# Attention probabilities transposed as 64-row tiles in two PSUM banks, with a longer lead and more buffers

## What was changed

The probabilities of a step are transposed by eight instructions, each of 64 rows by 128 columns, in place of four of 128 by 128. Rows 0 to 63 land in one PSUM bank, rows 64 to 127 in another, so one step takes both banks, and TensorE waits for the copy of the step before. The transposes of the outputs go to the banks of the output itself. Scores stand nine steps behind offsets (`LEAD`), reads of the scratch are placed one slot later (`READ_AFTER`), and there are 6 buffers for offsets (4), 16 places in the scratch (8) and 10 for the bias (8). Queries of the second sequence are loaded at other slots, and outputs are stored six slots later. The waits for `rel_w`, `bias_v` and `last_v` move from the end of the first phase to their first readers. Four small tiles of the last phase now lie in the space of `offs`.

```diff
+ROW_HALVES = (slice(0, P // 2), slice(P // 2, P))
...
-LEAD = 7
-READ_AFTER = 4
+LEAD = 9
+READ_AFTER = 5
...
-R_SLOTS, RD_SLOTS, BIAS_SLOTS = 4, 8, 8
+R_SLOTS, RD_SLOTS, BIAS_SLOTS = 6, 16, 10
+IN_FLIGHT = 8
...
+O_STORE = 10
...
@@ end of the first phase, SyncE @@
-            sp.wait_ge(rel_loaded, 16 * REL_PARTS)
-            sp.wait_ge(bias_v_loaded, 16)
-            sp.wait_ge(last_loaded, 16)
...
+        turned_halves = ps_t[:, :, 0:S // 2].rearrange("p a (c l) -> p a c l", c=NT)
...
@@ attention, SyncE @@
+            queries_at = {-Q_EARLY: 0, H - Q_EARLY: 1, H - 2: 2, H + 6: 3}
...
-                        turns = r // RD_SLOTS
-                        need(sp, bias_loaded[i], 16 * (STEPS // RD_SLOTS * b + turns), STEPS // RD_SLOTS * least + turns)
+                        turns = (r - RD_SLOTS) // IN_FLIGHT + 1
+                        need(sp, bias_loaded[i], 16 * (STEPS // IN_FLIGHT * b + turns), STEPS // IN_FLIGHT * least + turns)
...
@@ attention, GpSimd @@
+                        need(pool, bias_loaded[i], 16 * (STEPS // IN_FLIGHT * b + load // IN_FLIGHT), STEPS // IN_FLIGHT * least + load // IN_FLIGHT)
...
-                    lb = w // H - 2 + w % H - 4
-                    if w % (2 * H) in (4, 5) and there(lb, first, last) and LBS * b + lb < B * LBS - 2:
+                    lb = w // H - 2 + w % H - O_STORE
+                    if w % (2 * H) in (O_STORE, O_STORE + 1) and there(lb, first, last) and LBS * b + lb < B * LBS - 2:
...
@@ attention, VectorE @@
-                        nc.vector.tensor_copy(probs_t[:, lb % 2, :, h], ps_t[:, n % 2].rearrange("p (c l) -> p c l", c=NT)).then_inc(t_copied, 1)
+                        nc.vector.tensor_copy(probs_t[:, lb % 2, :, h].rearrange("p c (a l) -> p c a l", a=2),
+                                              turned_halves.rearrange("p a c l -> p c a l")).then_inc(t_copied, 1)
...
@@ attention, TensorE @@
-                        n = turn("p", t)
                         pe.wait_ge(exp_done, STEPS * b + t + 1)
-                        turn_free(b, n, first, last, least)
+                        need(pe, t_copied, STEPS * b + t, STEPS * least + t)
                         for c in range(NT):
-                            ins = nc.tensor.transpose(ps_t[:, n % 2, c * P:(c + 1) * P], bias[:, (STEPS * b + t) % BIAS_SLOTS, c * P:(c + 1) * P], identity[:])
+                            for rows in ROW_HALVES:
+                                ins = nc.tensor.transpose(turned_halves[:, rows.start // 64, c], bias[rows, (STEPS * b + t) % BIAS_SLOTS, c * P:(c + 1) * P],
+                                                          identity[rows, rows])
                         ins.then_inc(t_psum, 1)
...
-                            ins = nc.tensor.transpose(ps_t[:, n % 2, q * P:(q + 1) * P], src, identity[:])
+                            ins = nc.tensor.transpose(ps_out[:, x, q * P:(q + 1) * P], src, identity[:])
...
-                                if q == 0:
-                                    need(pe, out_copied, LBS // 2 * b + pair, LBS // 2 * least + pair)
+                                if q < 2:
+                                    before = 2 * (pair - 1) + q
+                                    need(pe, o_ready, LBS * b + before + 1, LBS * least + before + 1)
...
+                        if first and w == 0:
+                            pe.wait_ge(shared.rel_loaded, 16 * REL_PARTS)
```

More of the change, by code:

```diff
@@ L137, in __init__ @@
         self.last_v = sb("last_v", [P, VPAD])
-        self.stored = ctx.enter_context(nc.semaphore("qk_stored1"))
+        self.rel_loaded, self.bias_v_loaded, self.last_loaded = (
+            ctx.enter_context(nc.semaphore(n)) for n in ("rel_loaded", "bias_v_loaded", "last_loaded"))
         self.q_loaded = [ctx.enter_context(nc.semaphore(f"q_loaded{lb}")) for lb in range(LBS)]
@@ L227, in project_phase @@
         zeroed, ident_ready, eps_ready, v_zeroed = sem("zeroed"), sem("ident_ready"), sem("eps_ready"), sem("v_zeroed")
-        mask_made, last_zeroed, last_loaded, fold_ready = sem("mask_made"), sem("last_zeroed"), sem("last_loaded"), sem("fold_ready")
+        mask_made, last_zeroed, fold_ready = sem("mask_made"), sem("last_zeroed"), sem("fold_ready")
         select_zeroed, select_ready = sem("select_zeroed"), sem("select_ready")
-        w_loaded, bias_loaded, bias_v_loaded = sem("w_loaded"), sem("bias_loaded"), sem("bias_v_loaded")
-        table_loaded, rel_loaded = sem("table_loaded"), sem("rel_loaded")
+        w_loaded, bias_loaded, table_loaded = sem("w_loaded"), sem("bias_loaded"), sem("table_loaded")
         x_loaded = [sem(f"x_loaded{b}") for b in range(B)]
@@ L262, in _ @@
                 src = bass.AP(io["table_v"].tensor, io["table_v"].offset + (S - 1 - U_HIGH + part * n) * DK, [[DK, P], [1, n * DK]])
-                sp.dma_start(shared.rel_w[:, part * n:(part + 1) * n].rearrange("p v d -> p (v d)"), src).then_inc(rel_loaded, 16)
-            sp.dma_start(bias_v[:], io["L0_attn_bv"].rearrange("(a n) -> a n", a=1).partition_broadcast(P)).then_inc(bias_v_loaded, 16)
+                sp.dma_start(shared.rel_w[:, part * n:(part + 1) * n].rearrange("p v d -> p (v d)"), src).then_inc(shared.rel_loaded, 16)
+            sp.dma_start(bias_v[:], io["L0_attn_bv"].rearrange("(a n) -> a n", a=1).partition_broadcast(P)).then_inc(shared.bias_v_loaded, 16)
             sp.wait_ge(last_zeroed, 1)
-            sp.dma_start(shared.last_v[:, 0:DK], io["table_v"][EXT - 1:EXT].rearrange("a d -> (a d)").partition_broadcast(P)).then_inc(last_loaded, 16)
-            sp.wait_ge(rel_loaded, 16 * REL_PARTS)
-            sp.wait_ge(bias_v_loaded, 16)
-            sp.wait_ge(last_loaded, 16)
+            sp.dma_start(shared.last_v[:, 0:DK], io["table_v"][EXT - 1:EXT].rearrange("a d -> (a d)").partition_broadcast(P)).then_inc(shared.last_loaded, 16)
         @block.gpsimd
@@ L436, in slot_work @@
     return slot, slot - LEAD, slot - LEAD - 2, slot - LAG
[L439 to L456, removed]
 VALUES_AT = {4: (0, 0), 5: (0, 1), 7: (0, 2), 8: (1, 0), 10: (0, 3), 11: (1, 1), 13: (1, 2), 14: (1, 3),
@@ L463 @@
 assert all(CH * (q + 1) <= at < H + CH * q for at, (q, c) in VALUES_AT.items()) and len(VALUES_AT) == CHUNKS * NT
[L464 to L473, removed]
 FILL = [("V", 0, 0), ("V", 0, 1), ("T", 1, 0), ("T", 1, 1), ("QK", 1, 0), ("QK", 1, 1), ("QK", 1, 2), ("QK", 1, 3), ("V", 1, 0), ("V", 1, 1)]
@@ L521, in attention_phase @@
         r_psum, r_copied = sem("r_psum"), sem("r_copied")
-        r_written = [sem(f"r_written{i}") for i in range(RD_SLOTS)]
-        bias_loaded = [sem(f"bias_loaded{i}") for i in range(RD_SLOTS)]
+        r_written = [sem(f"r_written{i}") for i in range(IN_FLIGHT)]
+        bias_loaded = [sem(f"bias_loaded{i}") for i in range(IN_FLIGHT)]
         rest_filled = sem("rest_filled")
@@ L589, in start_last_loads @@
             for done in r_written:
-                sp.wait_ge(done, 16 * B * STEPS // RD_SLOTS)
+                sp.wait_ge(done, 16 * B * STEPS // IN_FLIGHT)
             sp.dma_start(last.wo_t, io["wo_attn"]).then_inc(last.wo_loaded, 16)
@@ L634, in body @@
                     r = slot
-                    lb, k = (slot + Q_EARLY) // H, (slot + Q_EARLY) % H
                     n, unit = filled_at(slot - 2)
@@ L638, in body @@
                         store_own(unit[2])
[L639 to L643, removed]
+                    for at, lb in queries_at.items():
+                        if not first and not last and at <= slot < at + 4:
+                            if slot == at:
+                                done = H * (lb + 1) - STEPS
+                                sp.wait_ge(s_psum, STEPS * b + done)
+                            load_queries(sp, turned, shared, q_dram, batch, lb, slot - at)
                     c, n = (slot + K_EARLY) // CH, (slot + K_EARLY) % CH
@@ L650, in body @@
                     if there(r, first, last):
-                        i = r % RD_SLOTS
+                        i = r % IN_FLIGHT
                         sp.wait_ge(r_copied, STEPS * b + r + 1)
-                        turns = r // RD_SLOTS
-                        need(sp, bias_loaded[i], 16 * (STEPS // RD_SLOTS * b + turns), STEPS // RD_SLOTS * least + turns)
+                        turns = (r - RD_SLOTS) // IN_FLIGHT + 1
+                        need(sp, bias_loaded[i], 16 * (STEPS // IN_FLIGHT * b + turns), STEPS // IN_FLIGHT * least + turns)
                         n = moved(r // H) + P
-                        sp.dma_start(offset_dram[i].rearrange("(p n) -> p n", p=P)[:, 0:n], offs[:, (STEPS * b + r) % R_SLOTS, 0:n]).then_inc(r_written[i], 16)
+                        sp.dma_start(offset_dram[r % RD_SLOTS].rearrange("(p n) -> p n", p=P)[:, 0:n], offs[:, (STEPS * b + r) % R_SLOTS, 0:n]).then_inc(r_written[i], 16)
             passes(sp, body)
@@ L675, in body @@
                     if there(load, first, last):
-                        i = load % RD_SLOTS
```

(50 more changed lines are left out.)

## The program it belongs to

```python
rel_pos = jnp.arange(L)[None, :] - jnp.arange(L)[:, None] + (MAX_LEN - 1)
rel_k = relative_k[rel_pos]
rel_v = relative_v[rel_pos]
scores = jnp.einsum('bhld,bhrd->bhlr', Q, K) * scale
scores = scores + jnp.einsum('bhld,lrd->bhlr', Q, rel_k)
attn = jax.nn.softmax(scores, axis=-1)
out = jnp.einsum('bhlr,bhrd->bhld', attn, V)
out = out + jnp.einsum('bhlr,lrd->bhld', attn, rel_v)
...
x = x + attention(layernorm(x)); x = x + cross_attention(layernorm(x), ctx); x = x + ffn(layernorm(x))
```

## Where the time went without the edit

| | before |
|---|---|
| time, median of 2 runs | 470.35 us (469.31 to 471.38) |
| profiled execution: time, span of the slowest core | 469.87 us, 468.1 us |
| span of the other cores | 458.0 to 466.7 us |
| TensorE busy (share of the span) | 420.2 us (90%) |
| VectorE busy | 307.6 us (66%) |
| ScalarE busy | 265.3 us (57%) |
| GpSimd busy | 137.5 us (29%) |
| DMA moved | 94.49 MB, mean 202 GB/s |
| offsets to scratch, issue to landing | 5.8 us (median) |
| bias from scratch, issue to landing | 6.1 us (median) |

### Profiler output for the unedited kernel

One profiled execution on the slowest core, in us unless ns is written; L12 is line 12 of the kernel. 1 busy time (PEld: TensorE's weight loads), 2 busy tenths in 40 slices (PEclk: granted clock), 3 DMA queues, 4 the chain that ended last, 5 costly groups with the idle time before them and its releaser, 6 DMA issues. The chain is left out here.

```text
span 468.1 us, 11403 instructions; the slowest of 8 cores (458.0 to 468.1 us)
## 1 busy us (share of the span) xinstructions
PE 420.2 (90%) x4351; PEld 291.5 (62%) x4351; DVE 307.6 (66%) x784; ACT 265.3 (57%) x573; POOL 137.5 (29%) x193
## 2 busy tenths in 40 slices
PE   4868897999999988999999999899957969889897
PEld 4646564656667754666666667666646825476797
DVE  3752486667677854767787677676213898987782
ACT  2544786767667745778877667653005114654740
POOL 4341122222222312223233222220005724562450
PEclk9787796599999997999999999899976979999999
DMA  7955898999999999888999998983942000000002
GB/s 197 287 181 148 230 322 268 289 303 297 264 328 289 284 305 289 271 262 264 292 326 300 282 271 271 293 260 98 304 131 68 1 0 1 1 1 1 0 1 91
DMA packets 43559, 94.49 MB, mean 202 GB/s; under 512 B 6960, under 2 KB 15280, under 8 KB 43248
## 3 DMA queue, kind: packets, MB, share of 16 engines
q1 hardware_dynamic: 33488, 61.50, 38.3%
q0 software_dynamic: 10016, 32.25, 27.2%
HBM read 49.69 MB, written 43.78 MB: 200 GB/s over the span
## 5 line engine op out<-in xcount | busy, mean ns | idle before, releaser
L680 POOL DMA_DIRECT2D bias<-offset_scratch x128 | 69.0, 539 | 213.2 <-DMA offset_scratch<-offs 174.3
L724 DVE CUSTOM_DVE_ANT_0 bias<-ap_s,bias 128x512 f32<-128x512 f32 x128 | 87.8, 686 | 51.2 <-issue 43.7
L824 ACT ACTIVATE bias<-bias,a_low 128x512 f32<-128x512 f32 x128 | 92.5, 722 | 24.7 <-DVE a_low L724 24.4
L742 DVE COPY probs_turned<-ap_t 128x512 f32<-128x512 f32 x128 | 88.1, 688 | 5.9 <-PE ap_t L911 5.9
L911 PE MATMUL ap_t<-identity,bias 128*128 128x128 f32 x512 | 89.8, 301 | 0.2 <-DVE probs_turned L742 0.2
L891 PE MATMUL ap_r<-table,q_st 64*128 64x320 f32 (+2 forms) x192 | 71.6, 422 | 15.2 <-ACT offs L805 8.3
L971 PEld LDWEIGHTS ap_rel<-probs_turned,rel_w 128*64 128x64 f32 x1792 | 62.9, 139 | 34.2 <-issue 31.2
L971 PE MATMUL ap_rel<-probs_turned,rel_w 128*64 128x64 f32 x1792 | 79.2, 231 | 0.4 <-DVE a_picked L763 0.4
L911 PEld LDWEIGHTS ap_t<-identity,bias 128*128 128x128 f32 x512 | 57.4, 148 | 30.5 <-issue 23.4
L902 PE MATMUL ap_s<-k_st,q_st 64*128 64x512 f32 x128 | 68.0, 531 | 2.2 <-DVE a_low L724 2.1
L807 ACT ACTIVATE offs<-ap_r 128x640 f32<-128x640 f32 x64 | 45.0, 702 | 32.0 <-PE ap_r L891 28.6
(11 more groups left out here) (181 smaller groups left out, 618.9 us busy)
## 6 DMA issues: line engine op xcount, KB each, us to landing
offset_scratch<-offs SPq DMA_DIRECT2D x96, 320.0 KB, 5.8
bias<-offset_scratch POOLq DMA_DIRECT2D x96, 256.0 KB, 6.1
offset_scratch<-offs SPq DMA_DIRECT2D x32, 256.0 KB, 5.1
bias<-offset_scratch POOLq DMA_DIRECT2D x32, 192.0 KB, 5.5
rel_w<-in_table_v SPq DMA_DIRECT2D x8, 640.0 KB, 15.9
q_st<-q_scratch SPq DMA_DIRECT2D x16, 128.0 KB, 6.7
k_st<-k_scratch SPq DMA_DIRECT2D x16, 128.0 KB, 6.6
probs_t<-in_w SPq DMA_DIRECT2D x2, 1024.0 KB, 10.0
```

Source lines behind the costliest of these rows:

```text
L680: pool.dma_start(bias[:, (STEPS * b + load) % BIAS_SLOTS, 0:moved(load // H)], bass.AP(offset_dram.tensor, offset_dram.offset + i * P * RW ...
L724: nc.vector.tensor_tensor_reduce(out=bias[:, place], in0=ps_s[:], in1=bias[:, place], scale=1.0, scalar=NEG, op0=ALU.add, op1=ALU.min, acc ...
L742: nc.vector.tensor_copy(probs_t[:, lb % 2, :, h], ps_t[:, n % 2].rearrange("p (c l) -> p c l", c=NT)).then_inc(t_copied, 1)
L824: nc.scalar.activation(bias[:, place], bias[:, place], ACT.Exp, bias=low[:, place:place + 1], scale=-1.0, accum_out=sums[:, lb, h:h + 1]). ...
```

## Forecast, written ahead of the run

TensorE was taken to set the pace, with DMA and VectorE close behind. 470.35 - 13 (row tiles) - 7 (lead, buffers) + 3 (filling, draining) + 3 (DMA that resists) = 456 us, range 441 to 472.

## Measured

The edit saved 4.0% of the run time.

| | before | after |
|---|---|---|
| time, median | 470.78 us (10 runs) | 451.62 us (11 runs) |
| ratio, 95% interval | | 0.9597 (0.9563 to 0.963) |
| profiled execution: time, span of the slowest core | 469.87, 468.1 us | 452.86, 451.1 us |
| TensorE busy | 420.2 us | 396.0 us |
| VectorE / ScalarE / GpSimd busy | 307.6 / 265.3 / 137.5 us | 305.4 / 263.6 / 137.4 us |

The kernel is 4.0% faster, 19 us. In some executions the cores of one die have a lower clock and take some per cent longer; ratios and intervals leave these out, the medians do not.

The account below looks back on a forecast made before the run.

Parts of the forecast that it names:

- TensorE set the pace before: Where the change acts, TensorE bounds the old kernel, busy all 40.00 us from 240 to 280 us at full clock.
- The halves overlap: Eight half-row weight loads a step, if the halves overlap, still cost about the 0.42 us that four were busy.
- the route to 500 us: Strongest contrary case: loads do not overlap, 0.84 us replaces 0.58 us over 115 steps, about 500 us; slower had chance 0.12.
- The row tiles: A step's transposes on TensorE go from 0.58 to 0.40 us, 23 us off over 128 steps.
- the 13 us of the sum: Part of the row tiles' 23 us counted as gained, since steps without values gain nothing.
- The steps without values: Already short steps, held by VectorE with one buffer for the copy, gain nothing.
- The longer lead and the buffers: Remove TensorE stalls: half of some 7 us lost at 160 to 200 us, as much again elsewhere, 7 us.
- 3 us of filling and draining: Two more steps of lead add about 3 us of filling and draining.
- The 3 us set aside for DMA that resists: Added to the sum, 3 us, because DMA more rarely holds at once its highest shown rate.
- The most that DMA could give: DMA can give at most 316/288, about 9%, of the 240 us from 80 to 320 us, 21 us.
- The late waits: Waits moved to the first readers bring at most 1 us.

## Looking back

### Why the prediction was right, and which of its sizes were not

The prediction was 456 us, in a range of 441 to 472 us, with faster as the likeliest. Measured were 451.6 us against 470.8 us, ratio 0.9597 (0.9563 to 0.963). The main cause is that TensorE, which set the pace, was given less to do: a step in which nothing waits went from 2.20 to 1.86 us. It gained until VectorE with its one copy buffer, and the DMA engines, held the steps. Undoing the row tiles and the longer lead with its buffers together put the kernel from 451.6 back to 462.3 us, and cutting the DMA traffic of the changed kernel took it from 451.6 to 431.8 us.

- TensorE set the pace before: right where it is full. It was busy for 40.00 of 40 us (240 to 280 us) at full clock, and with 41% less traffic in the offsets' round trip the old kernel still kept TensorE busy 40.00 of 40 us. But this cut also took the old kernel from 470.8 to 454.6 us, so the traffic cost it 16 us elsewhere, in stalls and in the low clock that went with them (28.3 us of it, 9.1 us with the cut).
- The halves overlap: right. Eight loads were busy for 0.48 us and not 0.84 us, so the route to 500 us fell away.
- The row tiles were to take a step's transposes from 0.58 to 0.40 us, 23 us in all. That size was right: 0.39 us in most steps. The sum missed that they also begin earlier, 0.28 to 0.34 us behind the scores in place of 0.43 to 0.48 us, so that a step gave up 0.33 us, 42 us in all. Of these, 10 to 13 us were kept (the row tiles put back alone took the kernel from 462.3 to 452.1 us; by the ratios to the old kernel run beside each it is 13 us). That this meets the 13 us of the sum is luck: the gain left out and what took it back again nearly cancel.
- The steps without values were to gain nothing because VectorE and the one copy buffer hold them: right in the main. From scores to scores they went from 1.69 to 1.64 us (1.55 us with the traffic cut), those with a product of the values from 2.20 to 2.01 us. At full clock, the transposes of 34 of a core's 128 steps wait for the copy of the step before (they begin 0.15 us behind it and 0.6 us or more behind the scores), 11 us late in sum, where the old kernel had one such step. With the traffic cut it is 30 steps and 10 us, so this lateness is not the DMA engines' doing. Whether a second copy buffer alone would help no run shows. The view of waits has only 3.1 us for it, as it counts from the modelled end of the product before.
- In the 128 steps TensorE's gaps rose from 11.8 to 19.8 us, 5.7 us of them ahead of the transposes (before 0.2 us), and its time at the low clock from 28.3 to 41.0 us. With less traffic in both kernels they rose at least as much, from 4.6 to 13.4 and from 9.1 to 27.0 us.
- The longer lead and the buffers were to give 7 us, less 3 us of filling and draining, as a term of its own. This is the term that was wrong in its form: with whole tiles the net gain was 6.5 us (462.3 to 455.8 us), but on top of the row tiles 0.5 us (452.1 to 451.6 us). With whole tiles the lead removed most of what the traffic cost: 6.6 us of gaps and 13.7 us of low clock were left. With row tiles 20 us of that cost stayed, the DMA engines 0.94 to 1.00 busy and the bias landing 7.2 us after issue in place of 6.1 us. The 3 us set aside for DMA that resists stood for this and was too small: the two gains make 16.7 us one by one and 10.7 us together. The most that DMA could give was taken from 316 GB/s, which is no ceiling: the old kernel shows 328 GB/s in one slice of 11.7 us, the new one 326 GB/s over 40 us.
- The filling by the lead: its order is right. The first scores come 4.5 us later than with the old lead (47.0 and 42.5 us).
- The late waits were sized at most 1 us. In proportion this was the largest miss: with the waits put back the first offsets come at 32.6 us and not 29.7 us, and the kernel took 455.2 us in place of 451.6 us. Before, they came at 33.9 us. A wait at the phase's end delayed the start of all engines behind it.

What the outputs' new banks and the moved loads and stores bring was not measured alone. With tiles, lead and buffers undone and all else kept, the kernel took 462.3 us beside 468.9 us of the old one in the same series, ratio 0.9891 (0.9783 to 0.9999). The late waits are some 4 us of that, and what is left is smaller than the interval.

### What to carry to other kernels

Two changes that each relieve the engine in front are not to be added up: look at how near the next resources are (here a DMA share of 0.94, and 1.37 us of a step's VectorE work beside steps of 1.69 us), and expect the sum to stop there. A wait of TensorE is read from where its product starts, behind the copy and behind the product before, and not from the idle time alone. A transpose of 32-bit data in two row halves into two banks runs faster than whole tiles where TensorE is full (0.39 us for 0.58 us), but it takes both banks, so that it has to wait for the copy of the step before. Waits belong to the first reader of the data: at the end of a phase, even a wait that looks almost over moves the start of every engine (here by 2.9 us).

### What the hardware showed that was not expected

Freeing TensorE lowered its clock: with whole tiles and the longer lead 13.7 us of the stretch ran at the low level, with row tiles 41.0 us. In the kernels measured here the low level went with TensorE's gaps: 4.6 us of gaps and 9.1 us of low clock, 6.6 and 13.7, 8.0 and 22.7, 11.8 and 28.3, 13.4 and 27.0, 19.8 and 41.0, 21.4 and 35.8, 23.3 and 38.1 us.

Products that use only one half of the rows let the next ones begin early: with half-row transposes behind the scores, the time from the scores' start to the transposes' start fell from 0.43 to 0.34 us, although the scores themselves are unchanged. The first loads of the half-row transposes begin 0.12 us behind the start of the scores (200.82 and 200.70 us); those of whole tiles began only 0.43 us behind it, together with their products. The transposes of the two halves start 1 to 4 ns apart.
